# Batch 0's moments in two lots, the projection weights on SyncE's queue, and matmuls on a zeroed tile while TensorE has no work

**Profiler page.** How to read it: one execution, slowest core, us unless ns; L and a number is a source line. 1 busy time by engine, 2 the same in 40 slices (tenths; PEclk the granted TensorE clock), 3 DMA queues, 4 the chain that set the end, 5 groups by cost and what they waited for, 6 DMA issues and landing times. The chain is left out here.

```text
span 707.1 us, 17358 instructions
## 1 busy us (share of the span) xinstructions
PE 663.7 (94%) x5576; PEld 471.6 (67%) x5640; DVE 547.1 (77%) x1005; ACT 578.2 (82%) x825; POOL 558.8 (79%) x290
## 2 busy tenths in 40 slices
PE   3889899999999999999999999999999998899997
PEld 1444566666666666666666666666666667789897
DVE  6885878888888888888888888888888876576431
ACT  2678788998998999989999999989989986877550
POOL 2326989998989989998999999999899945283590
PEclk9899999999999999999999999999999999999999
DMA  7896698999888889988898898998988960000001
GB/s 246 294 353 218 213 372 279 292 317 297 304 297 296 292 299 291 304 298 294 303 306 295 291 313 280 301 313 304 306 284 294 298 192 1 1 0 32 30 1 60
DMA packets 68301, 172.58 MB, mean 244 GB/s; under 512 B 9265, under 2 KB 26161, under 8 KB 68273
## 3 DMA queue, kind: packets, MB, share of 16 engines
q1 hardware_dynamic: 66160, 164.86, 69.9%
q10 hardware_dynamic: 1152, 4.19, 1.6%
q0 software_dynamic: 960, 3.15, 1.3%
HBM read 161.69 MB, written 10.49 MB: 243 GB/s over the span
## 5 line engine op out<-in xcount | busy, mean ns | idle before, releaser
L677 POOL TENSOR_TENSOR ring<-ring,neg_mask 128x1024 f32<-128x1024 f32 x224 | 472.8, 2150 | 31.6 <-DMA ring<-in_bias 31.5
L716 DVE CUSTOM_DVE_ANT_0 ring<-banks,ring 128x1024 f32<-128x1024 f32 x256 | 312.4, 1221 | 69.7 <-issue 57.2
L758 ACT ACTIVATE ring<-ring,neg_max 128x1024 f32<-128x1024 f32 x256 | 294.9, 1152 | 37.2 <-DVE neg_max L716 30.1
L818 PEld LDWEIGHTS banks<-ident,ring 128*128 128x128 f32 x2048 | 236.1, 140 | 66.5 <-DVE big L734 16.1
L818 PE MATMUL banks<-ident,ring 128*128 128x128 f32 x2048 | 268.4, 274 | 4.3 <-DVE big L734 1.4
L779 ACT ACTIVATE big<-banks 128x512 f32<-128x512 f32 x320 | 182.1, 590 | 11.7 <-PE banks L818 11.7
L807 PE MATMUL banks<-k_st,q_st 128*128 128x512 bf16 x479 | 145.8, 380 | 7.6 <-issue 3.0
L831 PE MATMUL banks<-big,v_st 128*32 128x256 f32 x2048 | 136.4, 385 | 0.0
L734 DVE COPY big<-banks 128x512 f32<-128x512 f32 x192 | 131.1, 683 | 2.0 <-PE banks L818 2.0
L831 PEld LDWEIGHTS banks<-big,v_st 128*32 128x32 f32 x2048 | 53.7, 109 | 43.5 <-issue 21.0
L807 PEld LDWEIGHTS banks<-k_st,q_st 128*128 128x128 bf16 x512 | 42.4, 98 | 50.7 <-DVE neg_max L716 35.8
(11 more groups left out here) (127 smaller groups left out, 537.6 us busy)
## 6 DMA issues: line engine op xcount, KB each, us to landing
ring<-in_bias SPq DMA_DIRECT2D x248, 512.0 KB, 4.6
q_st<-q_parts SPq DMA_DIRECT2D x64, 96.0 KB, 3.9
ring<-in_bias ACTq DMA_DIRECT2D x8, 512.0 KB, 6.8
k_st<-k_parts SPq DMA_DIRECT2D x64, 64.0 KB, 3.7
k_st<-k_parts SPq DMA_DIRECT2D x32, 96.0 KB, 3.7
ctx_all<-in_x SPq DMA_DIRECT2D x2, 1024.0 KB, 9.4
big<-in_mask SPq DMA_DIRECT2D x2, 1024.0 KB, 14.3
w<-in_W POOLq DMA_DIRECT2D x2, 1024.0 KB, 7.0
```

Of the source, the lines that this page charges most:

```text
L677: pool.tensor_tensor(ring[:, t, :], ring[:, t, :], neg_mask[:, bass.ds(u // H, 1), t, :].rearrange("p o k -> p (o k)"), ALU.add).then_inc( ...
L716: nc.vector.tensor_tensor_reduce(out=ring[:, t, :], in0=banks[:, s:s + 2, :].rearrange("p b n -> p (b n)"), in1=ring[:, t, :], scale=-1.0, ...
L758: act.activation(ring[:, t, :], ring[:, t, :], ACT.Exp, scale=-1.0, bias=neg_max[:, parity, t:t + 1]).then_inc(probs_ready, 1)
L818: last = nc.tensor.transpose(banks[:, pt_bank(half, t), k * P:(k + 1) * P], ring[:, t, kt * P:(kt + 1) * P], ident[:, :])
```

**Timings so far.**

| what | value |
|---|---|
| median of 3 runs | 709.53 us (709.01 to 709.60) |
| the profiled execution: time | 708.99 us |
| the profiled execution: span | 707.1 us |
| TensorE matmul, busy | 663.7 us (94%) |
| ScalarE, busy | 578.2 us (82%) |
| GpSimd, busy | 558.8 us (79%) |
| VectorE, busy | 547.1 us (77%) |
| TensorE in the first three of 40 slices, tenths busy | 3, 8, 8 |
| TensorE in the next 34 slices | 9, but for one 8 |
| HBM traffic over the span | 243 GB/s |

**Computes.**

```python
def _L0_cond_ref(src, src_mask, timestep, attention_bias, W_ada, b_ada, Wq, bq, Wk, bk, Wv, bv, Wo, bo, W1, b1, W2, b2, g2, beta2):
    B, S, D = src.shape
    emb = jax.nn.silu(_sin_emb(timestep)) @ W_ada + b_ada
    scale, shift = jnp.split(emb[:, None, :], 2, axis=-1)
    x = _ln(src) * (1.0 + scale) + shift
    q = (x @ Wq + bq).reshape(B, S, N_HEAD, HEAD_DIM).transpose(0, 2, 1, 3)
    k = (x @ Wk + bk).reshape(B, S, N_HEAD, HEAD_DIM).transpose(0, 2, 1, 3)
    v = (x @ Wv + bv).reshape(B, S, N_HEAD, HEAD_DIM).transpose(0, 2, 1, 3)
    scores = jnp.einsum('bhqd,bhkd->bhqk', q / math.sqrt(HEAD_DIM), k)
    scores = scores + attention_bias
    scores = jnp.where(src_mask, -jnp.inf, scores.astype(jnp.float32))
    probs = jax.nn.softmax(scores, axis=-1).astype(v.dtype)
    ctx = jnp.einsum('bhqk,bhkd->bhqd', probs, v)
    ctx = ctx.transpose(0, 2, 1, 3).reshape(B, S, D)
    x = x + (ctx @ Wo + bo)
    h = _ln(x) * g2 + beta2
    ff = _gelu2(h @ W1 + b1) @ W2 + b2
    return x + ff
```

**Change tried.** The moments of batch 0 are taken and turned into standard deviations in two lots (tiles 0 to 3, then 4 to 7); batch 1's remain one lot, and its statistics move between the blocks of group 0. W_q, W_k and W_v are loaded by SyncE behind x of batch 0, W_ada and b_ada, and ahead of the other constants and x of batch 1. b_ada gets a semaphore of its own. TensorE runs 18 matmuls on a zeroed bf16 tile before W_ada's, 8 after them and 4 after the first transposes; they write a PSUM bank that nothing reads before it is written again.

```diff
@@ -38,6 +38,7 @@
 NG = S // GN
 MASKS_BESIDE = -(-B * S // P // (B * NG - 1))
 QK = 2 * DC
+LOTS = ((0, 0, GT), (0, GT, T), (1, 0, T))
 LEAD = 2
 VW = 32
 QUADS = 4
@@ -170,6 +171,7 @@
         qk_parts = [carve(QK, PARTS, GN, dt=BF16), odd_parts]
         xT = [carve(DC, GN) for _ in range(NG)]
         residue = [carve(GN) for _ in range(RESIDUES)]
+        idle_tile = odd_parts[:, 0, 0, :]
         b_v = carve(D)
         b_ada = carve(2 * D)
         small = carve(32)
@@ -183,7 +185,8 @@
         consts_in, w_in, ffn_w_in = sem("consts_in"), sem("w_in"), sem("ffn_w_in")
         x_in_ready = [sem(f"x_in_ready{b}") for b in range(B)]
         x1_b_o_ready, x1_saved = sem("x1_b_o_ready"), sem("x1_saved")
-        early_in, w_ada_in = sem("early_in"), sem("w_ada_in")
+        early_in, w_ada_in, b_ada_in = sem("early_in"), sem("w_ada_in"), sem("b_ada_in")
+        idle_set = sem("idle_set")
         mask_in, mask_done = [sem(f"mask_in{b}") for b in range(B)], sem("mask_done")
         angle_ready, sin_ready, en_ready = sem("angle_ready"), sem("sin_ready"), sem("en_ready")
         silu_ready, ada_ready = sem("silu_ready"), sem("ada_ready")
@@ -229,7 +232,7 @@
 
         early_loads = [(t_i[:, :], as_row("itok", B)), (freqs, a["freqs"].rearrange("(p o) -> p o", o=1))]
         const_loads = [
-            (ident[:, :], a["ident"]), (b_ada, as_row("b_ada", 2 * D)), (b_q, by_dim_columns("bq")),
+            (ident[:, :], a["ident"]), (b_q, by_dim_columns("bq")),
             (b_k, by_dim_columns("bk")), (b_v, as_row("bv", D)), (b_o_row[:, :], as_row("bo", D)),
         ]
         b_1, b_1s = cols[:, 0:FC], cols[:, FC:2 * FC]
@@ -282,6 +285,9 @@
 
             load_x(0)
             sp.dma_start(w_ada, as_chunks("W_ada")).then_inc(w_ada_in, 16)
+            sp.dma_start(b_ada, as_row("b_ada", 2 * D), allow_slow_non_contiguous=True).then_inc(b_ada_in, 16)
+            for w, name in ((w_q, "Wq"), (w_k, "Wk"), (w_v, "Wv")):
+                sp.dma_start(w, as_chunks(name)).then_inc(w_in, 16)
             for dst, src in const_loads:
                 sp.dma_start(dst, src, allow_slow_non_contiguous=True).then_inc(consts_in, 16)
             load_x(1)
@@ -321,10 +327,7 @@
 
         @block.gpsimd
         def _(pool):
-            pool.wait_ge(x_in_ready[0], 16)
-            for w, name in ((w_q, "Wq"), (w_k, "Wk"), (w_v, "Wv")):
-                pool.dma_start(w, as_chunks(name)).then_inc(w_in, 16)
-
+            pool.memset(idle_tile, 0.0).then_inc(idle_set, 1)
             pool.memset(v_st[:, :, :, :], 0.0).then_inc(pool_step, 1)
             pool.wait_ge(pool_step, 1)
             pool.memset(v_st[:, :, :, HD:HD + 1], 1.0)
@@ -341,9 +344,11 @@
             act.wait_ge(sin_ready, 1)
             act.activation(e_neg, silu, ACT.Exp, scale=-1.0).then_inc(en_ready, 1)
 
-            def deviation(b):
-                act.wait_ge(var_ready, b + 1)
-                act.activation(rstd[:, b, :], mean_var[:, b, :, 1], ACT.Sqrt).then_inc(std_ready, 1)
+            def deviation(lot):
+                b, first, end = LOTS[lot]
+                act.wait_ge(var_ready, lot + 1)
+                act.activation(rstd[:, b, first:end], mean_var[:, b, first:end, 1], ACT.Sqrt)\
+                   .then_inc(std_ready, 1)
 
             deviation(0)
             act.wait_ge(w_in, 16 * 3)
@@ -374,6 +379,7 @@
                 act.activation(qk_parts[k % 2][:, n, 1, :], residue[m % RESIDUES], ACT.Copy)\
                    .then_inc(part2_ready, 1)
 
+            deviation(1)
             copy_xT(0)
             for t in range(HALF):
                 load_bias(act, 0, t)
@@ -389,11 +395,11 @@
                     if n > 0:
                         second_part(k, n - 1)
                     convert_mask(MASKS_BESIDE * k + n, MASKS_BESIDE * k + n + 1)
-                if g == 0 and b + 1 < B:
-                    deviation(b + 1)
                 if k + 1 < B * NG:
                     copy_xT(k + 1)
                 second_part(k, QK - 1)
+                if k == 0:
+                    deviation(2)
                 convert_mask(MASKS_BESIDE * k + QK, MASKS_BESIDE * (k + 1))
                 for t in range(HALF, T if k == 0 else HALF):
                     load_bias(act, 0, t)
@@ -443,16 +449,16 @@
                     last = nc.vector.bn_stats(stats[:, b, t, :], x1[:, b, t, :])
                 return last
 
-            def variance(b, first=0):
-
-                step(moments(b, range(first, T)))
-                for t in range(T):
+            def variance(lot):
+
+                b, first, end = LOTS[lot]
+                for t in range(first, end):
                     last = nc.vector.bn_aggr(mean_var[:, b, t, :], stats[:, b, t, :])
                 step(last)
-                nc.vector.tensor_scalar(mean_var[:, b, :, 1], mean_var[:, b, :, 1], EPS, None, ALU.add)\
-                  .then_inc(var_ready, 1)
-
-            moments(0, range(GT))
+                nc.vector.tensor_scalar(mean_var[:, b, first:end, 1], mean_var[:, b, first:end, 1], EPS, None,
+                                        ALU.add).then_inc(var_ready, 1)
+
+            step(moments(0, range(GT)))
             dve.wait_ge(en_ready, 1)
 
             step(nc.vector.tensor_scalar(e_neg, e_neg, 1.0, None, ALU.add))
@@ -460,20 +466,22 @@
             step(nc.vector.tensor_tensor(silu, silu, e_neg, ALU.mult))
             nc.vector.tensor_copy(silu_wide, silu.rearrange("p (c o) -> p c o", o=1)
                                   .broadcast_to([P, DC * B, P])).then_inc(silu_ready, 1)
-            variance(0, GT)
-            dve.wait_ge(consts_in, 16 * len(const_loads))
-            nc.vector.tensor_scalar(b_qs, b_q, HD ** -0.5, None, ALU.mult).then_inc(b_qs_ready, 1)
+            variance(0)
+            step(moments(0, range(GT, T)))
 
             def scale_x1(k):
 
                 b, g = divmod(k, NG)
                 tiles = range(g * GT, (g + 1) * GT)
+                if k <= NG:
+
+                    _, first, end = LOTS[k]
+                    dve.wait_ge(std_ready, k + 1)
+                    step(nc.vector.reciprocal(rstd[:, b, first:end], rstd[:, b, first:end]))
                 if g == 0:
 
-                    dve.wait_ge(std_ready, b + 1)
-                    step(nc.vector.reciprocal(rstd[:, b, :], rstd[:, b, :]))
-
                     dve.wait_ge(ada_ready, b + 1)
+                    dve.wait_ge(b_ada_in, 16)
                     step(nc.vector.tensor_tensor(mod[:, b, :], banks[:, 6 + b, :], b_ada, ALU.add))
                     step(nc.vector.tensor_scalar(mod[:, b, 0:D], mod[:, b, 0:D], 1.0, None, ALU.add))
                 for t in tiles:
@@ -500,10 +508,11 @@
 
             scale_x1(0)
             shift_x1(0)
+            variance(1)
+            dve.wait_ge(consts_in, 16 * len(const_loads))
+            nc.vector.tensor_scalar(b_qs, b_q, HD ** -0.5, None, ALU.mult).then_inc(b_qs_ready, 1)
             for k in range(B * NG):
                 b, g = divmod(k, NG)
-                if g == 0 and b + 1 < B:
-                    variance(b + 1)
                 if k == 0:
                     scale_x1(1)
                     shift_x1(1)
@@ -518,6 +527,10 @@
                       .then_inc(residue_ready, 1)
                     if b == 0 and n > 0:
                         third_part(k, n - 1)
+                    if k == 0 and n < 2:
+                        step(moments(1, range(n * GT, n * GT + GT)))
+                    if k == 0 and n == 2:
+                        variance(2)
                     if n < 2 and 0 < k < B * NG - 1:
                         (scale_x1, shift_x1)[n](k + 1)
                 if k + 1 < B * NG:
@@ -529,6 +542,13 @@
         def _(pe):
             pe.sem_inc(xT_saved, DC)
 
+            def idle_matmuls(count):
+                for _ in range(count):
+                    nc.tensor.matmul(banks[:, 5, :], idle_tile[:, 0:P], idle_tile, start=True, stop=True)
+
+            pe.wait_ge(idle_set, 1)
+            pe.wait_ge(early_in, 16 * len(early_loads))
+            idle_matmuls(18)
             pe.wait_ge(silu_ready, 1)
             pe.wait_ge(w_ada_in, 16)
             for i in range(B):
@@ -536,6 +556,7 @@
                     last = nc.tensor.matmul(banks[:, 6 + i, :], silu_wide[:, c * B + i, :], w_ada[:, c, :],
                                             start=(c == 0), stop=(c == DC - 1))
                 last.then_inc(ada_ready, 1)
+            idle_matmuls(8)
             pe.wait_ge(consts_in, 16 * len(const_loads))
 
             def transpose_x1(k):
@@ -549,6 +570,7 @@
                 last.then_inc(xT_ready, 1)
 
             transpose_x1(0)
+            idle_matmuls(4)
             pe.wait_ge(w_in, 16 * 3)
             for k in range(B * NG):
                 for n in range(QK):
```

**Effect.** Change in run time: -0.50%.

The changed kernel takes 705.42 us (median of 15 runs, 704.48 to 708.71) against 709.45 us of the kernel before beside it. The ratio is 0.9950, with a 95% interval of 0.9938 to 0.9962.

What follows compares the result with a forecast made beforehand. It took one chain through VectorE, TensorE and ScalarE to pace the first 62 us. About 4 us gained when group 0 ends, minus 0.3 at batch 1's mask, gave 3.7 us: 705.8 us, range 703.8 to 708.0.

Steps and rivals of the forecast that it cites:

- The first step: Start of the prologue: without statistics for tiles 4 to 7 and with W_ada's matmuls faster, first shift 1.6 us earlier.
- The second step: ScalarE's copies of W_q and W_k: their wait for W_v leaves the path, first projections near 19.6, 3 us earlier.
- The third step: Group 0's first projections: with the clock up sooner ScalarE paces them at 2.05 us a block, some 2 us less.
- The fourth step: Between VectorE's residues in group 0: batch 1's statistics, about 2.8 us, now stand there; 1 us counted as given back.
- The fifth step: End of group 0 and batch 1's mask: about 4 us gained, of which 0.3 us is lost at the mask.

**Why the prediction of 705.8 us was right, and by which reasons not.**

**The main cause of the outcome.** The kernel is 0.50% faster (705.42 us, ratio 0.9938 to 0.9962) because two things that VectorE needs before it turns to group 0's first projected block came over 5 us earlier together: the block itself (20.70 in place of 26.42 us) and VectorE's own hands, free when group 1's shift ends (21.07 in place of 26.31). In the kernel before, ScalarE's first read of the block started 0.11 us behind the end of that shift, and VectorE, which needs the result of that read, was idle for 0.83 us; so an earlier block alone could bring VectorE no more than that. The runs show that the weights' and the statistics' new places are both needed. With only the weights moved to SyncE's queue the kernel took 709.65 us beside 709.62 (ratio 0.9996); with everything but the weights 709.61 beside 709.99 (0.9993); with everything but the new place of batch 1's statistics 709.83 beside 709.56 (0.9995). The last of these had the block early (20.73) and VectorE late (free at 25.54). The reverse, VectorE free early and only the block late, was not run: with the late weights group 1's shift was late too (25.71), since ScalarE takes the second lot's square root behind the copies that wait for them. Of the other parts, leaving out the matmuls on the zeroed tile gave a ratio of 0.9971, and moving the second lot's variances ahead of the first scale again showed no cost (0.9936).

**The first step: the statistics of tiles 4 to 7 leave the chain, the first shift ends at 17.3 us instead of 18.94.** It ended at 16.71, but not for that reason. With all eight variances ahead of the scale again it ended at 17.09: these statistics run while VectorE waits for W_ada's product. What moved the shift is that product, whose eight matmuls took 3.70 us in place of 6.49 because the clock was up: without the matmuls on the zeroed tile they took 5.75 us, and the shift ended at 18.70, 0.2 us ahead of the kernel before. A second part of the change, which the prediction passes over, was needed with it: before, VectorE waited for the constants until 14.20 us ahead of that product, and in the changed kernel the last of them came at 14.41, 2 us after VectorE had gone on (it adds b_ada, which has its own semaphore now, at 12.24). No run leaves this out.

**The second step: the 7.03 us wait for W_v leaves the path, worth 3 us.** The place was right (the projections start at 18.65 us; 19.6 was forecast), the price was not: alone the move saves nothing. A wait of 7 us in a row says what ScalarE did, not what the end waited for. The Trainium skill, "DMA: Bandwidth & Descriptors", section "Queues, rings and completion order", says that each DMA engine takes turns between the queues that have work for it. No run here tests that rule by itself; the rows show only what the two places gave: from GpSimd's queue W_v, 256 KB issued at 9.48 us behind two like it, took 10.4 us to land while SyncE's x and mask were under way; from SyncE's queue, ahead of batch 1's x, it took 8.1 us from an issue at 4.43.

**The third step: 2 us from the clock in group 0.** The blocks of group 0 took 7.66 us on TensorE in place of 9.14, 1.5 us less, and the clock stood at 1.00 where it had been at 0.50. This is not the work of the matmuls on the zeroed tile alone: without them these blocks took 7.66 us as well, and what came back was W_ada's time (5.75 us). Of the whole, they carry some 0.0021 of the ratio (0.9971 without them, 0.9950 with them; the two intervals overlap a little). The Trainium skill, "TensorE: Matmul & The Clock Gate", Part 1, says that TensorE's clock is at half when it has been idle and rises with sustained work. The trace agrees: in the changed kernel the zeroed matmuls' weight loads start 0.43 us apart up to 7.40 us and then eight within 1.66 us, and W_ada's matmuls behind them run at once at the full clock.

**The fourth step: batch 1's statistics count as 1 us given back.** As a price this came out: the blocks of group 0 ended 5.4 us earlier on TensorE (26.31 in place of 31.71) and VectorE's fourth residue of the group 4.4 us earlier (29.84 in place of 34.20), so that 1.0 us was given back between them. What failed is that nothing else was said of this move. Taking the statistics out of the way of group 1's shift was a condition for the gain: with them in front of that shift again, and all else as in the changed kernel, TensorE filled two banks, waited 4.00 us for VectorE, its clock fell meanwhile (0.50 behind the wait), and the time was that of the kernel before.

**The fifth step: about 4 us when group 0 ends, and 0.3 us of them stop at batch 1's mask.** The first number was near: 4.4 us on VectorE, from 3.9 at the start of the projections and 1.5 from the blocks, less 1.0. The second was too small. ScalarE's last copy ahead of the mask came 5.2 us earlier (38.29 in place of 43.44), the mask's first tile 3.2. ScalarE waited 4.68 us for that mask in place of 2.70. The mask is issued 8 us behind the end of group 1's shift in both kernels (34.16 behind 26.31, 29.06 behind 21.07), since GpSimd issues six loads and makes a sum first and SyncE a store; that brought its issue forward by 5.1 us, and it then took 14.5 us to land in place of 12.6. That the mask alone stops the gain is not shown. With it loaded early the kernel's ratio was 0.9912 (0.9887 to 0.9936) in place of 0.9950, but its profiled execution, with 705.64 us slower than its median of 703.94, had only 0.6 us more at the end of the prologue; and with the second lot's variances moved, a kernel that did not wait for the mask in its profile ended the prologue at the same time as the changed one (55.61 against 55.47).

**The rest.** 3.2 us of the 4.0 between the two profiles are there when the heads begin. Some 0.35 more come in the heads and were not traced: the epilogue's first transposes start at 595.75 in place of 599.31. In the profile of the kernel before TensorE's clock fell in the epilogue as well (0.50 from 600 to 603 us; the eight transposes at 599.31 took 1.46 us), and in the one after it did not (1.00; 1.06 us). These 0.4 us belong to the single profiles: with batch 1's mask loaded early, and with the second lot's variances moved, the epilogue had the fall too. So the forecast of 3.7 us came close to the 4.0 measured in part by luck: 0.4 us more were gained in group 0 than it said, 0.9 us more were lost at and around the mask, and 0.8 us came later that it did not count.

**What to carry to other kernels.**

Several waits that end at the same moment hide one another: each looks long in the profile, and removing one alone can be worth nothing, as here. Before a wait is priced, ask what else the instruction behind it needs and when that is there, in the other engine's own queue too, and run each part of a change alone and left out. Then follow the gain to the next transfer that is issued behind a store or a chain of other engines, for there part of it may stop.

**What the runs showed of the hardware that was not expected.**

TensorE ran at half its clock from the start, though the clock column shows 1.00 there: in the kernel before the weight loads of W_ada's matmuls start 0.85 us apart, as those of the projections do later in the stretch granted 0.50. A stretch ahead of the first change of clock is read from durations, not from that column. The clock rose behind matmuls on zeroed operands too: the weight loads of the changed kernel's matmuls on the zeroed tile start 0.43 us apart up to 7.40 us and then eight within 1.66 us.

A fall came after a short pause: in the kernel before, TensorE was idle from 17.0 to 19.05 us, and in the middle of the eight transposes behind it (1.46 us, against 1.06 at the full clock) the clock went to half. A longer pause did not always bring it: without the matmuls on the zeroed tile TensorE was idle from 16.1 to 18.80 us, and the eight transposes behind it took 1.06 us.

VectorE's third parts, 0.68 us each when alone, took far longer beside GpSimd's sum. Timeline of the kernel after:

```profile
...
24.19 0.68 DVE L506 TENSOR_TENSOR big<-big 128x512 bf16<-128x512 f32 x1
...
26.25 2.37 POOL L713 TENSOR_TENSOR x_b_o<-ctx_all,b_o_row 128x1024 f32<-128x1024 f32 x1
...
26.89 2.29 DVE L506 TENSOR_TENSOR big<-big 128x512 bf16<-128x512 f32 x1
...
```

The second of these rows on VectorE ends 0.56 us behind GpSimd's. Another pair of rows shows it with GpSimd's sum out of the way: a third part in group 1 took 2.05 us from 38.18 beside a sum that ran from 37.17 for 2.50 us, and with batch 1's mask loaded early, when that sum came only at 42.71, the same operation took 0.68 us from 38.17. GpSimd's sum itself took 2.37 us at 26.25, 2.50 at 37.17 and 2.48 at 42.71.
